# Third-layer sums on ScalarE in pieces, merged early sums, a tower spread over two passes, and layer 0 one contraction later

**Profile.** How to read it: one execution, slowest core, us unless ns; L and a number is a source line. 1 busy time by engine, 2 the same in 40 slices (tenths; PEclk the granted TensorE clock), 3 DMA queues, 4 the chain that set the end, 5 groups by cost and what they waited for, 6 DMA issues and landing times.

```text
span 632.8 us, 9649 instructions
## 1 busy us (share of the span) xinstructions
PE 613.3 (97%) x3793; PEld 262.4 (41%) x3796; DVE 595.5 (94%) x295; ACT 114.2 (18%) x193; POOL 422.1 (67%) x262
## 2 busy tenths in 40 slices
PE   6899999999999999999999999999999999998998
PEld 3555656553333333343334333343333433342443
DVE  1589999989999999999999999999999999999995
ACT  1303020311301203121211303012031211110101
POOL 5778787888888888888888888888888700000000
PEclk9999999999999999999999999999999999999999
DMA  6557346658747184753919266380936538091200
GB/s 196 152 145 239 101 116 250 196 105 288 218 136 280 32 258 136 228 188 100 315 15 346 63 204 216 101 311 7 321 99 209 205 85 323 8 349 55 68 13 0
DMA packets 60563, 105.66 MB, mean 167 GB/s; under 512 B 16241, under 2 KB 27873, under 8 KB 60530
## 3 DMA queue, kind: packets, MB, share of 16 engines
q1 hardware_dynamic: 34914, 73.21, 33.2%
q10 hardware_dynamic: 17424, 29.87, 16.1%
q0 software_dynamic: 8192, 2.11, 3.6%
HBM read 72.42 MB, written 2.10 MB: 118 GB/s over the span
## 4 chain that ended last, share of the span: by engine, by line
PE 55%; DVE 17%; issue 16%; DMA 5%; ACTq 3%; ACT 2%; POOL 1%; DVEq 0%; SPq 0%
PE banks L858 29%; DVE prod L576 13%; PE banks L831 10%; PE banks L746 6%; PE banks L727 4%; ACTq L217 3%; DVE prod L588 3%; DMA xrep<-x_scratch 2%; PE banks L877 2%; DMA yrep<-y_all 2%; PE banks L757 2%; POOL emb L242 1%; PE banks L869 1%; DVE zt L625 1%; PE banks L795 1%
## 5 line engine op out<-in xcount | busy, mean ns | idle before, releaser
L242 POOL DMA_INDIRECT emb<-in_table,rows_sb x256 | 421.6, 1647 | 77.9 <-issue 77.6
L576 DVE TENSOR_TENSOR prod<-xrep,yrep 128x2048 f32<-128x2048 f32 x207 | 457.9, 2281 | 3.3 <-PE banks L858 1.7
L858 PE MATMUL banks<-prod,w_sb 128*64 128x512 f32 x1664 | 376.2, 595 | 4.1 <-DVE prod L576 2.5
L858 PEld LDWEIGHTS banks<-prod,w_sb 128*64 128x64 f32 x1664 | 115.6, 137 | 227.1 <-issue 203.7
L831 PE MATMUL banks<-prod,w_sb 128*64 128x256 f32 x768 | 87.6, 382 | 3.2 <-DVE prod L588 2.1
L588 DVE TENSOR_TENSOR prod<-xrep,banks 128x2048 f32<-128x2048 f32 x28 | 62.3, 2281 | 12.7 <-DMA xrep<-x_scratch 11.5
L402 ACT ACTIVATE squares<-banks 128x1024 f32<-128x1024 f32 x60 | 58.2, 1023 | 72.2 <-PE banks L727 72.2
L831 PEld LDWEIGHTS banks<-prod,w_sb 128*64 128x64 f32 x768 | 53.7, 137 | 36.2 <-issue 7.4
L746 PE MATMUL banks<-squares,w_sb 128*64 128x512 f32 (+1 forms) x272 | 63.7, 569 | 0.2 <-ACT squares L412 0.2
L588 DVE TENSOR_TENSOR prod<-xrep,yrep 128x2048 f32<-128x2048 f32 x20 | 44.8, 2287 | 1.8 <-PE banks L831 1.8
L727 PE MATMUL banks<-emb,pick_sb 32*128 32x256 f32 (+1 forms) x544 | 36.7, 387 | 1.8 <-DMA emb<-in_table,rows_sb 0.8
(11 more groups left out here) (52 smaller groups left out, 106.3 us busy)
## 6 DMA issues: line engine op xcount, KB each, us to landing
xrep<-x_scratch SPq DMA_DIRECT2D x112, 512.0 KB, 6.7
yrep<-y_all ACTq DMA_DIRECT2D x102, 256.0 KB, 7.1
xrep<-x_scratch SPq DMA_DIRECT2D x32, 256.0 KB, 5.2
emb<-in_table,rows_sb POOLq DMA_INDIRECT x256
yrep<-y_all SPq DMA_DIRECT2D x14, 128.0 KB
x_scratch<-emb SPq DMA_DIRECT2D x52, 32.0 KB
w_sb<-in_w ACTq DMA_DIRECT2D x2, 512.0 KB, 6.8
yrep<-y_all ACTq DMA_DIRECT2D x6, 128.0 KB
```

What stands on the lines that cost most here:

```text
L242: nc.gpsimd.indirect_dma_start(emb[slot][:, j * DIM:j * DIM + DIM], None, table, bass.IndirectOffsetOnAxis(ap=rows_sb[:, JS * p + j:JS * p ...
L576: nc.vector.tensor_tensor(prod[t % RING][:], xr[:, t:t + 1, :].to_broadcast([P, SS, COLS]), yr[:], ALU.mult).then_inc(prod_ready, 1)
L858: mm = nc.tensor.matmul(to[UNITS * c:UNITS * c + UNITS, :], w[:, t, s, :], prod[t % RING][:, s, HALF * c:HALF * c + HALF], start=(t == 0 a ...
```

**Timings so far.**

- time, median of 3 runs: 634.08 us (633.39 to 635.25)
- the profiled execution's own time: 634.61 us
- its span in the profile: 632.8 us
- TensorE (PE) busy: 613.3 us, 97%
- VectorE (DVE) busy: 595.5 us, 94%
- ScalarE (ACT) busy: 114.2 us, 18%
- granted TensorE clock: 1.00 in every slice
- DMA: 105.66 MB, mean 167 GB/s

**Computes.**

```python
e = jnp.stack([tbl_f[ids[:, f]] for f in range(32)], axis=1)      # (1024, 32, 16)
x0 = xk = e
for W in (W0, W1, W2):                                            # (32, 32 or 64, 64)
    xk = relu(einsum('bmd,bhd,mhk->bkd', x0, xk, W))
    outs.append(sum(xk, axis=2))                                  # the sums: over d, 16 numbers
z = concatenate(outs, axis=1)                                     # (1024, 192)
h = concatenate([z, dense_ctx], axis=1)                           # (1024, 208)
h = maximum(h @ W_top1 + b_top1, 0)                               # 512
h = maximum(h @ W_top2 + b_top2, 0)                               # 256
y = h @ W_top3                                                    # (1024, 1)
```

**Change tried.** The sums of layer 2 of most pairs are taken by ScalarE: `sums_of` runs one activation per 16 columns with `accum_out`, 32 of them a pair, 24 ahead of the relu of layer 0 and 8 after the relu of layer 1. VectorE's joint sum covers layers 0 and 1 only. The single sums of the first pairs are merged into joint ones. In the tower, `hidden1` of a group stays in the even pass, and `hidden2` and `scores` move to the odd pass after it. The sums of layer 0 on TensorE move from after contractions 0 and 2 to after 1 and 3, and its weighting from after 2, 3, 4, 5, 6 to after 2, 4, 5, 6, 7. The last passes are rearranged to match.

```diff
+EARLY = 24
...
+        pieces_out = sb("pieces_out", [P, HALF])
...
         def wait_reduced(engine, n, p):
-            if isinstance(p, int) and p < (4, 4, 3)[n]:
-                engine.wait_ge(reduced[n], p + 1)
+            if n == 2 and not (isinstance(p, int) and p < 2):
+                engine.wait_ge(summed2, p - 1)
             else:
-                engine.wait_ge(reduced_all, p - (3, 2, 1)[n])
+                engine.wait_ge(reduced, p + n + 1)
...
             def load_features(g):
                 wait_reduced(sp, 2, 2 * g + 1)
                 sp.nop(nofuse=True)
-                sp.wait_ge(mlp_free, g + 1)
-                sp.nop(nofuse=True)
+                if not (isinstance(g, int) and g == 0):
+                    sp.wait_ge(h1_done, g)
+                    sp.nop(nofuse=True)
...
+            def sums_of(n, p, some=range(ROWS)):
+                act.wait_ge(relued[n], p + 1)
+                for r in some:
+                    piece = nc.scalar.activation(pieces_out[:, DIM * r:DIM * r + DIM], y[n][:, DIM * r:DIM * r + DIM],
+                                                 ACT.Relu, accum_out=zt[:, bass.ds(p + n, 1), n, r])
+                if some.stop == ROWS:
+                    piece.then_inc(summed2 if n == 2 else summed1, 1)
...
             def both_layers(i, n):            # ScalarE
                 p = pair(i, n)[0]
                 squares_of(i, n + 1)
+                sums_of(2, p - 2, range(EARLY))
                 relu0(i, n + 1)
                 relu1(i, n)
                 if n % 2 == 0:
-                    tower(2 * i + (n - 4) // 2)
+                    rectify_h1(2 * i + (n - 4) // 2)
+                    sums_of(2, p - 2, range(EARLY, ROWS))
+                else:
+                    sums_of(2, p - 2, range(EARLY, ROWS))
+                    rectify_h2(2 * i + (n - 5) // 2)
+                    keep_score(2 * i + (n - 5) // 2)
                 relu2(p - 1)
...
             last = PAIRS - 1
+            sums_of(2, last - 2, range(ROWS // 2))
+            rectify_h2(OLAST - 2)
+            sums_of(2, last - 2, range(ROWS // 2, ROWS))
+            keep_score(OLAST - 2)
             relu1(ROUNDS, 7)
-            tower(OLAST - 1)
+            act.wait_ge(summed2, last - 3)
+            sums_of(1, last, range(ROWS // 2))
+            rectify_h1(OLAST - 1)
+            sums_of(1, last, range(ROWS // 2, ROWS))
+            rectify_h2(OLAST - 1)
+            keep_score(OLAST - 1)
             relu2(last - 1)
+            act.wait_ge(summed1, 1)
+            sums_of(2, last - 1)
             act.wait_ge(prod_used, first2(last) + TS)
...
+            def reduce_first():               # VectorE
+                dve.wait_ge(relued[0], 1)
+                nc.vector.tensor_reduce(zt[:, 0, 0, :], y[0][:].rearrange("p (r d) -> p r d", d=DIM), AXX,
+                                        ALU.add).then_inc(reduced, 1)
+
+            def reduce_together(p, layers=2):
-                for n in range(3):
+                for n in range(layers):
                     dve.wait_ge(relued[n], p + 2 - n)
-                nc.vector.tensor_reduce(zt[:, bass.ds(p + 1, 1), :, :].rearrange("u o n r -> u (o n r)"),
-                                        y_all[:].rearrange("p n (r d) -> p (n r) d", d=DIM), AXX,
-                                        ALU.add).then_inc(reduced_all, 1)
+                nc.vector.tensor_reduce(zt[:, bass.ds(p + 1, 1), 0:layers, :].rearrange("u o n r -> u (o n r)"),
+                                        y_all[:, 0:layers, :].rearrange("p n (r d) -> p (n r) d", d=DIM), AXX,
+                                        ALU.add).then_inc(reduced, 1)
...
             for p in range(HALVED):
-                half_layer1(p, 0, {1: ((0, p),)} if p else {})
-                half_layer1(p, 1, {0: ((2, 0),)} if p == 1 else {} if p else {1: ((0, 0),)})
-                half_layer2(p, 0, {2: ((1, p),)} if 0 < p < HALVED - 1 else {})
-                half_layer2(p, 1, {} if p else {0: ((1, p),)})
-            reduce_d(2, 1)
-            layer1(0, 3, {1: ((1, 2),), 3: ((0, 3),), 5: ((2, 2),)})
-            layer1(0, 4, {1: ((1, 3),), 5: ((0, 4),)})
+                for c in range(2):
+                    half_layer1(p, c)         # reduce_first() in here for p == 0
+                for c in range(2):
+                    half_layer2(p, c)
+                reduce_together(p, 3 if p else 2)
+            layer1(0, 3, {})
+            layer1(0, 4, {5: 3})
...
-                layer2(i, n - 1, {})
-                layer1(i, n + 1, {4: (p,)})
+                layer2(i, n - 1)
+                layer1(i, n + 1, {4: p})
...
-            layer2(ROUNDS, 6, {6: ((1, last),)})
+            layer2(ROUNDS, 6)
...
                 products(first2(last) + t, t, xrep[1], yrep2[1])
-                if t == 2:
-                    reduce_d(2, last - 1)
...
-            def layer2(p, group=None):        # TensorE
+            def layer2(p, lower=None, upper=None):
                 pe.wait_ge(relued[2], p)
                 for t in range(TS):
                     contract(first2(p), t, w2_sb, acc[2])
-                    if t == 1 and group is not None:
-                        hidden1(group)
-                    if t == 4 and group is not None:
-                        hidden2(group)
-                    if t == 6 and group is not None:
-                        scores(group)
+                    if t == 1 and lower is not None:
+                        hidden1(lower)
+                    if t == 4 and upper is not None:
+                        hidden2(upper)
+                    if t == 6 and upper is not None:
+                        scores(upper)
...
-            sums_at = {0: (0,), 2: (1,)}
-            layer0_at = {2: (0,), 3: (1,), 4: (2,), 5: (3,), 6: (4,)}
+            sums_at = {1: (0,), 3: (1,)}
+            layer0_at = {2: (0,), 4: (1,), 5: (2,), 6: (3,), 7: (4,)}
...
-                layer2(pair(i, n - 1)[0], 2 * i + (n - 4) // 2 if n % 2 == 0 else None)
+                if n % 2 == 0:
+                    layer2(pair(i, n - 1)[0], lower=2 * i + (n - 4) // 2)
+                else:
+                    layer2(pair(i, n - 1)[0], upper=2 * i + (n - 5) // 2)
...
-            layer1(ROUNDS, 7, {}, {})
+            pe.wait_ge(relued[1], last)
+            for t in range(TS):
+                contract(first1(last), t, w1_sb, acc[1])
+                if t == 2:
+                    hidden2(OLAST - 2)
+                if t == 4:
+                    scores(OLAST - 2)
             last_dense()
-            layer2(last - 1, OLAST - 1)
+            layer2(last - 1, OLAST - 1, OLAST - 1)
```

More of the change, by code:

```diff
@@ L146, in cin_tower @@
         relued = [sem(f"relued{n}") for n in range(3)]
-        reduced = [sem(f"reduced{n}") for n in range(3)]
-        reduced_all = sem("reduced_all")
+        reduced = sem("reduced")
+        summed1 = sem("summed1")
+        summed2 = sem("summed2")
         yrep1_in = [sem(f"yrep1_in{b}") for b in range(2)]
@@ L374, in _ @@
             load_features(OLAST - 1)
-            sp.wait_ge(reduced[1], HALVED + 2)
+            sp.wait_ge(summed1, 1)
             sp.wait_ge(h1_done, OLAST)
@@ L497, in keep_score @@
                 nc.scalar.copy(score[:, bass.ds(g * GROUP, GROUP)], score_acc).then_inc(mlp_free, 1)
[L499 to L502, removed]
             act.dma_start(pick_sb[:], pick).then_inc(pick_in, 16)
@@ L550, in _ @@
             last = PAIRS - 1
+            sums_of(2, last - 2, range(ROWS // 2))
+            rectify_h2(OLAST - 2)
+            sums_of(2, last - 2, range(ROWS // 2, ROWS))
+            keep_score(OLAST - 2)
             relu1(ROUNDS, 7)
-            tower(OLAST - 1)
+            act.wait_ge(summed2, last - 3)
[4 more added lines that the diff above has]
+            keep_score(OLAST - 1)
             relu2(last - 1)
+            act.wait_ge(summed1, 1)
+            sums_of(2, last - 1)
             act.wait_ge(prod_used, first2(last) + TS)
-            act.wait_ge(reduced[2], HALVED + 1)
+            act.wait_ge(summed2, last - 2)
             for a in range(2):
@@ L589, in half_products, with half_layer1 @@
                                         ALU.mult).then_inc(prod_ready, 1)
-            def half_layer1(p, c, between):
+            def half_layer1(p, c):
                 dve.wait_ge(spread_done, p + 2 if p else c + 1)
@@ L600, in half_layer1, with half_layer2 @@
                     half_products(first1(p) + TS // 2 * c, u, c, xrep[p % 2], rows(p, c))
-                    for m, of in between.get(u, ()):
-                        reduce_d(m, of)
-            def half_layer2(p, c, between):
+                    if p == 0 and c == 1 and u == 1:
+                        reduce_first()
+            def half_layer2(p, c):
                 if p == c == 0:
@@ L612, in half_layer2 @@
                     half_products(first2(p) + TS // 2 * c, u, c, xrep[p % 2], rows2)
[L613 to L621, removed]
-                for n in range(3):
+            def reduce_first():
```

(14 more changed lines are left out.)

**After the run.** The edit saved 0.89% of the run time.

The changed kernel takes 629.3 us (median of 6 runs, 628.26 to 629.84) against 634.22 us of the kernel before in all its 6 runs. The ratio is 0.9911, with a 95% interval of 0.989 to 0.9932: it is faster, by 4 to 7 us, 5.6 us by the ratio. The profiled execution took 628.26 us with a span of 626.2 us; before, 634.61 and 632.8.

What follows compares the result with a forecast made beforehand. VectorE was taken to bound the middle, TensorE a close second. Joint sums save 5.9 us, the end 1.35, early merging 1.0: 8.2 us, less about 1 us for the moving limit and start waits, giving 627 us, range 623 to 632.

Steps and rivals of the forecast that it cites:

- VectorE's time is the path, and 8.2 us leave it: On VectorE: smaller joint sums save 5.9 us, two sums leaving the end 1.35, merged early sums 1.0; 8.2 us in all.
- The twelve early single sums: VectorE at the start: 8.1 us of single sums become one single, one double and three triple ones, 7.1 us; 1.0 us less.
- two sums that left the end: VectorE at the end: two of the fourteen single sums go to ScalarE, 1.35 us off VectorE.
- The slack of TensorE: TensorE between 220 and 540 us: its 9.5 us of waiting for products, about 1.1 us a pair, covers the 0.53 us saved.
- the limit that moves: Between VectorE and TensorE: about 1 us taken off the gain for this and for waits at the start.
- The rearrangement: On TensorE: the split of the tower evens its load; no time of its own was given.
- The pieces on ScalarE: ScalarE, 32 a pair: 0.25 to 0.3 us each, 6 to 7 us for the early 24, which fit.
- The named danger: ScalarE pieces cost 0.5 us or more, TensorE and VectorE stall 1 us a pair, about 638 us; chance of slower 0.05.
- The later layer 0: ScalarE's 4.27 us of issuing copies begins about a contraction later, which yrep1's use one layer later should bear.

**Why the change helped, and by a little less than forecast.**

**The main cause.** VectorE had the pace of the kernel before, with TensorE close behind: VectorE's own work is 36.89 us a pair, and with its waits a pair took 37.05 us. Eleven joint sums went from 1.74 to 1.21 us, the single sums were merged or left, and VectorE's busy time fell by 8.4 us; its own work is now 36.36 us a pair. The time fell from 634.22 to 629.3 us, because TensorE then became the limit. It needs 73.38 us for two pairs, 0.5 us below the old step of 73.87 us and 0.66 us above VectorE's new need of 72.72 us. That TensorE holds back the rest is shown by taking work from TensorE alone: in the changed kernel, without one of four weightings of layer 0, VectorE ran at 36.36 us a pair without a wait and the time was 624.29 us, 5.0 us less. The same relief in the kernel before gave 3.5 us, so TensorE already cost something there.

**VectorE's time is the path, and 8.2 us leave it: right in the cause and in the sum.** With one weighting less on TensorE in both, the old sums give a ratio of 0.9945 to the kernel before and the new ones 0.9832: a difference of 1.13%, 7.2 us. One more microsecond is lost at the very end, where the last sum waits for the last relu: 1.90 us before, 2.96 us after, and 2.95 us also in the changed kernel with less TensorE work. Together they are the forecast 8.2 us. Its parts were less exact. The twelve early single sums did not become one single, one double and three triple sums of 7.1 us, but one single, two double and two triple ones of 6.6 us, since ScalarE has the sum of layer 2 from the third pair on. And of the 1.35 us of two sums that left the end, 1.06 us came back as that longer wait.

**The slack of TensorE: wrong, and the step that failed.** The forecast took the 9.5 us in 24 waits of the weight loads, 1.1 us a pair, as room that covers the 0.53 us taken from VectorE, and subtracted only about 1 us in all for the limit that moves and for waits at the start. Of those 9.5 us, 24 x 0.28 = 6.7 us is the spacing that any two loads have. The real room was about 0.3 us a pair, less than 0.53. The limit took back 7.2 - 5.6 = 1.6 us by the ratios, and the end 1.06 us more, about 2.6 us in all where the forecast had 1. So the change gave 5.6 us by the ratio and 4.9 by the medians, where 7 were forecast.

**The rearrangement: undersized.** The forecast named the split of the tower as something that evens TensorE's load, and gave it no time of its own. With all sums still on VectorE, the new order gave 0.25% (632.8 us); with the sums moved but the old order, 0.31% (632.11 us); together 0.89%. The parts add up to 0.56%. The gap of 0.33% is hardly larger than the noise of the three ratios, whose intervals reach 0.15 to 0.2% to each side. A closer pair of runs is clearer: with the sums moved and layer 0 at its old places, splitting the tower alone took the time from 632.11 to 629.57 us, every execution with the split below every one without. So about half of the gain hangs on the split. The waits fit this: in the old order TensorE must wait inside one pass for h1, which ScalarE rectifies only after the issuing of its copies (up to 1.8 us with the sums moved, where the load's ordinary gap is 0.81, and 1.5 us in all beyond those gaps), and it waits for products 4.0 us beyond the ordinary spacing where the changed kernel has 2.1 us. In the changed kernel `hidden2` comes a pass later and never waits beyond its ordinary gap.

**The pieces on ScalarE: right, and cheaper than forecast.** 0.25 to 0.3 us were forecast for one, 6 to 7 us for the early 24; they took 0.20 us each, 4.9 us, and ScalarE still waited 3.67 us for layer 0. The named danger, pieces of 0.5 us or more, did not come. The Trainium skill, "Perfetto Trace Analysis", section "Optimizing Scalar/DVE Operations", says that the data-access overhead of an operation shows about twice in its profiled latency, since half of the latency overlaps with the next instruction. The trace agrees: a piece has two records of 207 and 193 ns but costs 200 ns in all.

**The later layer 0: right that it is borne, for one reason only.** The forecast said that the copies' late issue should be borne. It is, with the tower split: 629.57 us with layer 0 at its old places against 629.3. With the tower whole in one pass the same lateness brought 641.8 us, 1.28% or about 8 us more by the ratios than with the early layer 0: h1 queues behind the copies, and `hidden2` waits for it in the same pass (9.6 us beyond the ordinary gaps).

**Open.** The merging of the early sums was not tried by itself. At the first product after the first steady joint sum, VectorE was 2.1 us ahead (207.73 against 209.82 us), of which 0.53 is that joint sum's own saving; how much of the rest is the merging and how much shorter waits isn't told apart. Which of the two rearrangements carries the 0.25% wasn't separated in the kernel with the old sums.

**What to carry to other kernels.**

When two engines are within 1% of each other, compare their own work over a whole period of the schedule, from the distance of one repeated instruction in a stretch without waits, and not from busy shares, shares of the chain or sums of waits: a wait row counts the ordinary spacing of a pipelined instruction too. Relief of the leading engine is worth only the distance to the next one. And when an engine of low occupancy issues copies, look at what stands behind the issuing in its queue; a consumer moved one pass later can turn a stall into nothing.

**What was not expected of the hardware.**

A piece with a running sum is two instructions in the trace, the activation and a read of the accumulator, and the pair costs 0.20 us at 16 columns; 32 of them do for 6.4 us of ScalarE what costs VectorE 0.53 us inside a joint sum. It cost the kernel nothing that these runs show, since ScalarE was busy only 18% of the span.

A stall of TensorE cost more than its length once. In the kernel with the whole tower and the late layer 0, the first tower pass, in steps of 2 us (length, then busy time and count of PE, PEld, DVE, ACT, POOL, granted clock, DMA share, GB/s):

```profile
192.00:194.00 2.00, 1.51 (x8) 0.29 (x4) 2.00 (x2) 0.00 (x0) 1.70 (x2) 1.00 1.01 329
194.00:196.00 2.00, 0.49 (x4) 0.49 (x5) 2.00 (x2) 1.68 (x11) 1.70 (x2) 0.97 1.03 399
196.00:198.00 2.00, 2.00 (x12) 2.00 (x11) 0.82 (x1) 1.03 (x11) 1.70 (x2) 0.50 1.04 390
198.00:200.00 2.00, 2.00 (x10) 1.11 (x10) 0.00 (x0) 0.63 (x2) 1.70 (x2) 0.67 1.03 381
200.00:202.00 2.00, 2.00 (x12) 0.70 (x10) 0.93 (x1) 0.00 (x0) 1.39 (x3) 1.00 0.37 114
```

TensorE was busy 1.51 and 0.49 us of the two steps from 192 to 196 us, in which it waited for h1; then the granted clock stood at 0.50, the lower of its two levels (1.2 GHz), and at 0.67 in the step after, and the sixteen loads of `hidden2` took 3.16 us where they take 1.86 us elsewhere. VectorE's longest wait for TensorE, 4.25 us, lies here. The Trainium skill, "TensorE: Matmul & The Clock Gate", section "What's actually happening", ties the 1.2 GHz level to an idle array; this stretch agrees, with the idle time just named, but idle time of this size did not always lower the clock. It stood at 1.00 in the five tower passes after it, in one of which the loads waited 2.92 us, a little longer than the 2.88 us here. So the clock is a small part of the 641.8 us only.
